# Full attention in a vision tower: side jobs at other chunks of a turn, and the last row's chain in another turn

**Profiler page.** How to read it: one execution, slowest core, us unless ns; L and a number is a source line. 1 busy time by engine, 2 the same in 40 slices (tenths; PEclk the granted TensorE clock), 3 DMA queues, 4 the chain that set the end, 5 groups by cost and what they waited for, 6 DMA issues and landing times. The chain is left out here.

```text
span 3756.8 us, 52174 instructions
## 1 busy us (share of the span) xinstructions
PE 2999.4 (80%) x18466; PEld 1440.6 (38%) x18467; DVE 2563.4 (68%) x4537; ACT 2123.2 (57%) x4316; POOL 681.2 (18%) x677
## 2 busy tenths in 40 slices
PE   4549999999999999965888888849996887671585
PEld 4324433433343344322333333323233764461453
DVE  3629999899999999966877778424442443393596
ACT  2129999899989889954565566613332230220342
POOL 0320111111111111212000000123441000105553
PEclk9979999999999999986899999969998898875898
DMA  2051111111211111112000000153324132370112
GB/s 51 1 129 24 23 23 32 34 23 29 49 34 23 23 34 23 23 31 82 9 7 14 11 10 7 38 116 73 74 63 113 41 67 53 90 167 18 35 31 62
DMA packets 125273, 168.25 MB, mean 45 GB/s; under 512 B 87993, under 2 KB 99642, under 8 KB 117074
## 3 DMA queue, kind: packets, MB, share of 16 engines
q1 hardware_dynamic: 110400, 153.63, 18.2%
q0 software_dynamic: 5248, 5.71, 0.6%
q10 hardware_dynamic: 9393, 5.88, 0.5%
HBM read 86.94 MB, written 40.19 MB: 34 GB/s over the span
## 5 line engine op out<-in xcount | busy, mean ns | idle before, releaser
L1131 DVE TENSOR_REDUCE att_NM<-att_ring 128x1 f32<-128x1024 f32 x1024 | 1183.2, 1219 | 101.9 <-PE att_ring L922 98.9
L999 ACT ACTIVATE att_ring<-att_ring,att_NM 128x1024 f32<-128x1024 f32 x1024 | 1114.0, 1088 | 115.3 <-DVE att_NM L1131 113.9
L920 PE MATMUL att_ring<-att_q,att_k 64*128 64x512 f32 x2048 | 1057.4, 626 | 66.7 <-ACT att_ring L999 35.5
L922 PE MATMUL att_ring<-att_q,att_k 64*128 64x512 f32 x2048 | 1057.5, 627 | 0.0
L920 PEld LDWEIGHTS att_ring<-att_q,att_k 64*128 64x128 f32 x2048 | 332.2, 187 | 686.1 <-ACT att_ring L999 479.5
L1677 DVE TENSOR_REDUCE gqa_NM<-gqa_ring 128x1 f32<-128x512 f32 (+3 forms) x640 | 350.7, 604 | 109.2 <-PE gqa_ring L1475 58.6
L1614 ACT ACTIVATE gqa_PT<-gqa_ring 128x512 f32<-128x512 f32 (+3 forms) x640 | 313.5, 542 | 158.9 <-PE gqa_ring L1498 94.2
L922 PEld LDWEIGHTS att_ring<-att_q,att_k 64*128 64x128 f32 x2048 | 332.0, 187 | 0.0
L2048 DVE TENSOR_TENSOR moe_hh<-moe_sg,moe_p 128x484 f32<-128x484 f32 x204 | 134.4, 659 | 200.1 <-ACT moe_sg L1985 200.1
L1475 PE MATMUL gqa_ring<-gqa_KS,gqa_QS 128*128 128x512 bf16 (+3 forms) x640 | 221.4, 377 | 50.9 <-ACT gqa_PT L1614 17.5
L1498 PE MATMUL gqa_ring<-gqa_QS,gqa_KS 128*128 128x512 bf16 (+3 forms) x640 | 223.2, 362 | 29.2 <-ACT gqa_PT L1614 20.4
(11 more groups left out here) (521 smaller groups left out, 4542.3 us busy)
## 6 DMA issues: line engine op xcount, KB each, us to landing
moe_xw<-route_weights SPq DMA_DIRECT2D x17, 968.0 KB, 7.2
att_k<-att_k SPq DMA_DIRECT2D x32, 512.2 KB, 7.1
att_q<-att_q SPq DMA_DIRECT2D x32, 512.2 KB, 7.8
n_T<-h SPq DMA_DIRECT2D x40, 192.0 KB, 4.2
by_freq<-stu_Yf SPq DMA_DIRECT2D x16, 320.0 KB
stu_YT<-by_freq SPq DMA_DIRECT2D x16, 320.0 KB, 5.4
moe_fs<-x_moe SPq DMA_DIRECT2D x4, 1028.5 KB, 10.5
sel_X<-in_x SPq DMA_DIRECT2D x4, 1024.0 KB
```

The source lines that it names most:

```text
L920: nc.tensor.matmul(to[0:TT, 0:512], lo[0:64, par, TT * t:TT * t + TT], mlo[0:64, par, CK * ck:CK * ck + 512], start=True, stop=True)
L922: nc.tensor.matmul(to[0:TT, 512:1024], hi[64:128, par, TT * t:TT * t + TT], mhi[64:128, par, CK * ck + 512:CK * ck + 1024], start=True, st ...
L999: nc.scalar.activation(to[0:TT, :], to[0:TT, :], ACT.Exp, bias=NM[0:TT, turn % 2, g, ck:ck + 1], accum_out=SS[0:TT, turn % 2, g, ck:ck + 1 ...
L1131: nc.vector.tensor_reduce(NM[0:TT, turn % 2, g, ck:ck + 1], slot("score", turn, n)[0:TT, :], AX.X, ALU.max, negate=True).then_inc(S["max_r ...
```

**Timings so far.**

- time, median of 3 runs (range): 3755.28 us (3754.47 to 3757.45)
- profiled execution: time, span: 3758.54 us, 3756.8 us
- TensorE (PE), VectorE (DVE), ScalarE (ACT) busy in the span: 80%, 68%, 57%
- L1131, maximum of a chunk, VectorE x1024: 1183.2 us, 1219 ns each; 101.9 us idle before
- L999, exponentials of a chunk, ScalarE x1024: 1114.0 us, 1088 ns each; 115.3 us idle before
- L999, read of the sum, ScalarE x1024: 197.5 us, 193 ns each

**Task.**

```python
b, n, d = x.shape
h = Wqkv.shape[1] // (3 * d)
qkv = x @ Wqkv + bqkv
q, k, v = jnp.reshape(qkv, (3, b, n, d, h))
score = jnp.einsum('bnqh,btqh->bnth', q, k) * d ** (-0.5)
attn = jax.nn.softmax(score, axis=1)
av = jnp.einsum('bnnh,bnqh->bnqh', attn, v)
out = av.reshape(b, n, d * h) @ W0 + b0
```

**Modification.** The twelve side jobs no longer come in three blocks. Value jobs stood behind chunks 2, 5, 8 and 11 and now stand behind 10, 22, 34 and 46. Projections stood behind 18 to 38 in steps of four and now stand behind 2, 6, 14, 18, 26 and 30. The two diagonal jobs move from 42 and 46 to 38 and 50. The last turn, which has no projections, has a table of its own. The last row's chain moves from the fourth turn of its sequence to the first turn of the next one, with other chunks; for the last sequence it stays in its last turn. Two tiles get a second buffer for that.

```diff
@@ -592,9 +592,9 @@
         pr = r.sb("pr", [128, NROW])
         ql = r.sb("ql", [128, 4])
         kl = r.sb("kl", [128, 2])
-        LS = r.sb("LS", [128, HP, 2, NT + 1])
+        LS = r.sb("LS", [128, 2, HP, 2, NT + 1])
         LE = r.sb("LE", [128, NG, NT + 1])
-        VL = r.sb("VL", [1, HP, 2, 64])
+        VL = r.sb("VL", [1, 2, HP, 2, 64])
         VP = r.sb("VP", [1, NG, 64])
         lm = r.sb("lm", [128, NG])
         lx = r.sb("lx", [NG, 1])
@@ -641,18 +641,27 @@
         DL = NVW + NPR
         NSIDE = NVW + NPR + NDL
 
+        side_full = {**{10 + 12 * j: j for j in range(NVW)}, **{n: NVW + i for i, n in enumerate((2, 6, 14, 18, 26, 30))},
+                     **{38 + 12 * j: DL + j for j in range(NDL)}}
+        side_end = {**{2 + 4 * j: j for j in range(NVW)}, **{38 + 12 * j: DL + j for j in range(NDL)}}
+        side_at = lambda turn: side_full if turn < NTURN - 1 else side_end
+
         def own(turn, j):
 
-            return NPR + NSIDE * turn + (j if turn < NTURN - 1 or j < NVW else j - NPR) + 1
-
-        VW_AT = {2 + 3 * j: j for j in range(NVW)}
-        PROJ_AT = {18 + 4 * j: NVW + j for j in range(NPR)}
-        DL_AT = {42 + 4 * j: DL + j for j in range(NDL)}
-        SIDE_AT = {**VW_AT, **PROJ_AT, **DL_AT}
+            table = side_at(turn)
+            return NPR + NSIDE * turn + [table[n] for n in sorted(table)].index(j) + 1
+
         TURN_AT = {53 + 5 * j: j for j in range(len(G))}
-        LAST_AT = {16 + 8 * j: j for j in range(4)}
-        LAST_OUT_AT = {14: 0, 18: 1, 26: 2, 30: 3, 34: 4, 42: 5}
-        LAST_EXP_AT = 28
+        LAST_AT = {8: 0, 16: 1, 24: 2, 32: 3}
+        LAST_OUT_AT = {4: 0, 10: 1, 18: 2, 20: 3, 26: 4, 34: 5}
+        LAST_EXP_AT = 19
+
+        def of_last(turn, n):
+
+            if turn == NTURN - 1:
+                return B - 1, n - 12
+            return (turn // HP - 1, n) if turn % HP == 0 and turn > 0 else (0, -1)
+
         JOIN_AT, WEIGHTS_AT, AT_AT = 4, 7, 10
         YADD_AT = {n + 2: j for n, j in TURN_AT.items()}
@@ -660,12 +669,13 @@
         for turn in range(NTURN):
             for n in range(PER):
                 jobs.append(("score", turn, n))
-                if n in SIDE_AT and (turn < NTURN - 1 or SIDE_AT[n] not in PROJ_AT.values()):
-                    jobs.append(("side", turn, SIDE_AT[n]))
+                if n in side_at(turn):
+                    jobs.append(("side", turn, side_at(turn)[n]))
                 if n in TURN_AT and turn % HP == 0 and turn > 0:
                     jobs.append(("turn", turn // HP - 1, TURN_AT[n]))
-                if n in LAST_AT and turn % HP == HP - 1:
-                    jobs.append(("last", turn // HP, LAST_AT[n]))
+                of, when = of_last(turn, n)
+                if when in LAST_AT:
+                    jobs.append(("last", of, LAST_AT[when]))
         jobs += [("turn", B - 1, j) for j in range(len(G))]
         number = {job: i for i, job in enumerate(jobs)}
@@ -744,7 +754,7 @@
 
             @block.gpsimd
             def _(pool):
-                nc.gpsimd.memset(LS[:, :, :, NT], -1e30).then_inc(S["zeroed_pool"], 1)
+                nc.gpsimd.memset(LS[:, :, :, :, NT].rearrange("p a c h -> p (a c) h"), -1e30).then_inc(S["zeroed_pool"], 1)
                 pool.wait_ge(S["zeroed_dve"], 6)
 
                 def products(turn):
@@ -921,12 +931,13 @@
                                          mlo[0:64, par, CK * ck:CK * ck + 512], start=True, stop=True)
                         nc.tensor.matmul(to[0:TT, 512:1024], hi[64:128, par, TT * t:TT * t + TT],
                                          mhi[64:128, par, CK * ck + 512:CK * ck + 1024], start=True, stop=True).then_inc(S["scores_ready"], 1)
-                        if n in SIDE_AT and (turn < NTURN - 1 or SIDE_AT[n] not in PROJ_AT.values()):
-                            side(turn, SIDE_AT[n])
+                        if n in side_at(turn):
+                            side(turn, side_at(turn)[n])
                         if n in TURN_AT and hp == 0 and b > 0:
                             turn_columns(b - 1, TURN_AT[n])
-                        if n in LAST_AT and hp == HP - 1:
-                            last_row(b, LAST_AT[n])
+                        of, when = of_last(turn, n)
+                        if when in LAST_AT:
+                            last_row(of, LAST_AT[when])
                 for j in range(len(G)):
                     turn_columns(B - 1, j)
@@ -998,12 +1009,13 @@
                         to = slot("score", turn, n)
                         nc.scalar.activation(to[0:TT, :], to[0:TT, :], ACT.Exp, bias=NM[0:TT, turn % 2, g, ck:ck + 1],
                                              accum_out=SS[0:TT, turn % 2, g, ck:ck + 1]).then_inc(S["exp_done"], 1)
-                        if n in SIDE_AT and (turn < NTURN - 1 or SIDE_AT[n] not in PROJ_AT.values()):
-                            side(turn, SIDE_AT[n])
+                        if n in side_at(turn):
+                            side(turn, side_at(turn)[n])
                         if n == WEIGHTS_AT and turn > 0:
                             weights(turn - 1)
-                        if n == LAST_EXP_AT and turn % HP == HP - 1:
-                            act.wait_ge(S["last_less"], turn // HP + 1)
+                        of, when = of_last(turn, n)
+                        if when == LAST_EXP_AT:
+                            act.wait_ge(S["last_less"], of + 1)
                             nc.scalar.activation(LE[:, :, :], LE[:, :, :], ACT.Exp).then_inc(S["last_exped"], 1)
                 weights(NTURN - 1)
@@ -1077,10 +1089,10 @@
 
                     hp, pP = turn % HP, slot("side", turn, j)
                     dve.wait_ge(S["side_done"], own(turn, j))
-                    ins = nc.vector.tensor_copy(LS[:, hp, :, 4 * j:4 * j + 4], pP[:, 512:520].rearrange("p (t h) -> p h t", h=2))
+                    ins = nc.vector.tensor_copy(LS[:, turn // HP % 2, hp, :, 4 * j:4 * j + 4], pP[:, 512:520].rearrange("p (t h) -> p h t", h=2))
                     if j == NVW - 1:
-                        nc.vector.tensor_copy(LS[0:1, hp, :, NT], pP[0:1, 520:522])
-                        ins = nc.vector.tensor_copy(VL[:, hp, :, :].rearrange("p h o -> p (h o)"), pP[0:1, 640:768])
+                        nc.vector.tensor_copy(LS[0:1, turn // HP % 2, hp, :, NT], pP[0:1, 520:522])
+                        ins = nc.vector.tensor_copy(VL[:, turn // HP % 2, hp, :, :].rearrange("p h o -> p (h o)"), pP[0:1, 640:768])
                     ins.then_inc(S["last_out"], 1)
 
                 def last_row(b, part):
@@ -1089,7 +1101,7 @@
                         ins.then_inc(S["last_made"], 1)
                         dve.wait_ge(S["last_made"], 7 * b + n)
 
-                    scores = LS[:, :, :, :].rearrange("p a h t -> p (a h) t")
+                    scores = LS[:, b % 2, :, :, :].rearrange("p a h t -> p (a h) t")
                     if part == 0:
                         if b == 0:
                             dve.wait_ge(S["zeroed_pool"], 1)
@@ -1112,7 +1124,7 @@
                         made(4, nc.vector.reciprocal(lr[:, :], slot("last", b, 2)[0:1, 0:NG]))
                         made(5, nc.vector.tensor_tensor(la[:, :], LE[0:1, :, NT], lr[:, :], ALU.mult))
                         wide = la[:, :].rearrange("p (g a) -> p g a", a=1).to_broadcast((1, NG, 64))
-                        made(6, nc.vector.tensor_tensor(VP[:, :, :], VL[:, :, :, :].rearrange("p a h o -> p (a h) o"), wide, ALU.mult))
+                        made(6, nc.vector.tensor_tensor(VP[:, :, :], VL[:, b % 2, :, :, :].rearrange("p a h o -> p (a h) o"), wide, ALU.mult))
                         made(7, nc.vector.tensor_reduce(accl[:, :], VP[:, :, :].rearrange("p g o -> p o g"), AX.X, ALU.add))
                     else:
                         dve.wait_ge(S["last_turned"], 4 * b + 4)
@@ -1130,12 +1142,13 @@
                         dve.wait_ge(S["scores_ready"], m + 1)
                         nc.vector.tensor_reduce(NM[0:TT, turn % 2, g, ck:ck + 1], slot("score", turn, n)[0:TT, :], AX.X, ALU.max,
                                                 negate=True).then_inc(S["max_ready"], 1)
-                        if n in VW_AT:
-                            last_scores(turn, VW_AT[n])
-                        if n in LAST_OUT_AT and hp == HP - 1:
-                            last_row(b, LAST_OUT_AT[n])
-                        if n in PROJ_AT and turn < NTURN - 1:
-                            j = PROJ_AT[n]
+                        j = side_at(turn)[n] if n in side_at(turn) else NSIDE
+                        if j < NVW:
+                            last_scores(turn, j)
+                        of, when = of_last(turn, n)
+                        if when in LAST_OUT_AT:
+                            last_row(of, LAST_OUT_AT[when])
+                        if NVW <= j < DL:
                             dve.wait_ge(S["side_done"], own(turn, j))
                             if j == NVW and turn > 0:
```

**After the run.** New time over old: 1.0028, so close to no change.

The median went from 3754.88 us to 3765.64 us over 14 runs each, ratio 1.0028, 95% interval 1.0020 to 1.0036, 10.76 us between the medians. The profiled execution took 3766.18 us, span 3764.4; the mean granted clock of TensorE was 0.916 of full speed in it and in the one before, so the clock does not part them. No chunk was added (x1024 in both).

The account below looks back on a forecast made before the run. VectorE was taken as the bound in the attention, so only its idle time could move. Value and diagonal jobs would give 0 to 7 us over 16 turns, the chain 0 to -3 us: 3751 us, range 3740 to 3763.

Parts of the forecast that it names:

- TensorE's absence, longer than the ring's lead: In the attention, TensorE is away at a value job longer than the ring's lead of about two chunks, leaving VectorE idle.
- one job at chunk 10: The value job behind chunk 10 of a plain turn, covered by the joining of sums, with a gap of 0 to 0.3 us.
- a gap does not come from crowding: The next turn's first value job, after 20 undisturbed chunks, still costs 0.88 us, so crowding was not held to cause gaps.
- three in the open at 0.88: After the change, three value jobs of a plain turn stand uncovered, each with a VectorE gap of 0.88 us.
- 2.6 to 2.9: Forecast sum in us of the value jobs' gaps in a plain turn after the change, against 2.86 before.
- The old second job's 0.76: VectorE's idle time in us behind the second value job of the third turn before the change, counted in the 2.86.
- The way to the other side: Strongest slower case: open gaps grow to 1.21 us behind projections four chunks ahead, 16 us, giving 3768 us; slower had chance 0.20.
- The second diagonal job's 0.2: VectorE's 0.20 us gap behind the second diagonal job, which might be given back as that job moves further from the first.
- The chain: The last row's chain: its new exponential wait against earlier maxima that free TensorE, together about 0 to -3 us.
- The new wait of the chain's sum for its exponentials: The chain's exponential now lies one chunk before VectorE wants it: a wait of perhaps 0.4 us, four times.

**Why the prediction was wrong.**

**Main cause.** A plain turn, one without the last row's chain and the output's columns, grew from 82.51 to 83.10 us. The change moved four side jobs a turn, which make value rows (value jobs) and take TensorE about 2 us each, away from VectorE's own extra work, the joining of the turn before (0.55 us after chunk 4, 1.07 us after chunk 10). While VectorE does that work, TensorE catches up and the job's gap, VectorE's idle time behind it, is hidden. In the old places it hid part of the second job's gap and all of the fourth's; in the new ones only most of the first's. Taking the cover away on both sides shows its size: with the joining moved behind the value jobs the old kernel's plain turn went from 82.51 to 84.13 us, with the weights (the 1.07 us) moved off the first value job the changed kernel's went from 83.10 to 84.10. So the old places had 1.62 us of cover and the new ones 1.00, and that difference is, to 0.03 us, the 0.59 us by which a plain turn grew. With the joining put ahead of two of the spread jobs the plain turn came back to 82.56 us.

**Why spreading gave nothing in return.** Without cover the two arrangements are equal to 0.03 us, but that is a balance. The traces show it in the lead, the time from a value job's start on TensorE to the end of VectorE's chunk ahead of it. It is 2.10 us in both kernels for the one job that stands at least twelve chunks behind any projection and any other value job. In the old places, uncovered, the other three stood three chunks behind a value job and had 1.89; in the new ones the other three stand four chunks behind a projection and have 1.79. Spreading took 0.21 us of crowding from three jobs, and the projections put 0.31 in its place. The difference, 3 x 0.10 = 0.30 us a turn, came back at the first diagonal job, which costs 0.91 instead of 1.21. No run moved the projections alone; an estimate from these leads is that spread value jobs out of their reach would save up to 0.9 us a turn (3 x 0.31).

**The sum of the 9.55 us in the attention.** The eight turns that are plain before and after gave 4.5 us. The three pairs of a fourth turn and the first one behind it gave 7.45 us. With the chain moved alone these pairs grew by only 0.1 us in its trace; with the jobs spread as well, the fourth turns lose 0.59 us each and the first ones 1.85 each (99.27 us against 97.42). So it is chain and spread jobs in one turn that cost. The first turn gave back 0.6 and the last 1.8.

**Right:** that TensorE's absence, longer than the ring's lead, makes the gap; that one job at chunk 10 is nearly covered (0.19 us, forecast 0 to 0.3). Half right: that a gap does not come from crowding; 0.88 us of it does not, but crowding cost 0.21 us of lead at each of three jobs.

**The step that failed:** "three in the open at 0.88". That was the gap of the first job of a turn, the shortest, in a rested ring. Measured in the new places: 1.31, 1.32 and 0.89, and 3.71 us a turn with the covered one, where 2.6 to 2.9 were forecast. Two things were left out at the second and third job, where the time from the end of one maximum to the start of the next is 1.48 us instead of the first job's 0.95: these jobs have ten products and take TensorE 2.10 us instead of 1.88 (0.22 us), and behind a projection the lead is 1.79 us instead of 2.10 (0.31 us). So the wait of VectorE's copy for the job was put at nothing in the new places, though the third job before had shown one of 0.32. The old second job's 0.76 was taken for its natural gap, though the joining at chunk 4 had shortened it; uncovered, it is 1.22.

**The way to the other side** was named: gaps of about 1.2 us because projections stand four chunks ahead, 0.33 us in each of three open jobs, and 3768 us. By the leads this was right in kind, 0.31 us in two of them; the last one, behind chunk 46, stands 16 chunks behind the last projection. It knew nothing of the longer jobs and the lost cover, so that its total came within 3 us of 3765.64 is in part luck. The second diagonal job's 0.2 stayed where it was expected to vanish.

**The chain** was forecast at 0 to -3 us. With it moved alone the kernel took 4.1 us more, interval 0.8 to 7.5, with only 0.4 of it in the attention of its trace; where the rest lies stays open. With the spread jobs the first turn of a later sequence grew further. In its VectorE timeline,

```profile
628.89 0.17 DVE L1092 COPY att_LS<-att_ring 128x8 f32<-128x8 f32 x1 [0.97 <-PE att_ring L870]
...
693.66 2.36 DVE L1143 TENSOR_REDUCE att_NM<-att_ring 128x1 f32<-128x1024 f32 x2 [1.72 <-PE att_ring L932]
```

the copy behind chunk 10 waits 0.97 instead of the 0.19 of a plain turn, and the chunk after the output's columns 1.72, where it had 0.96 before. This share is read from the trace; no run took it apart. The new wait of the chain's sum for its exponentials was 0.34 us in the three first turns, near the 0.4 forecast.

**What to carry to other kernels.**

Before side jobs are spread, look at what the slow engine does beside each of them: a job that seems to cost nothing may be hidden by that engine's own extra work, and "evenly" can mean "in the open". Look too at which job then stands just ahead: here spreading traded crowding for projections. Price a job in a new place by a turn in which it stands uncovered (here the first turn, which has no joining), and behind the jobs that it will have ahead of it, not by its cheapest example. Where several engines share a ring of slots, count the distance between jobs in slots, and move the filler work together with the jobs that need it.

**What the runs showed of the hardware.**

Matmul, maximum and exponential kept their durations (VectorE's maximum 1219 ns before, 1214 after), and most plain turns repeat within 0.02 us.

Not expected was that a small VectorE step can be held up by GpSimd. With the joining put ahead of two value jobs, a product of 1x8 numbers on VectorE took 1.98 us in three turns, and a scaling of 8x8 numbers 2.36 us in one. Everywhere else in the seven traces these steps took 0.15 and 0.22 us. Each time a GpSimd product was running when the step began, and the step ended within 0.02 us of it. VectorE's maxima begun beside GpSimd products in the same trace kept their 1.22 us. What the difference hangs on, no run here takes apart.

That value jobs three chunks apart and twelve chunks apart, both uncovered, give the same turn (84.13 and 84.10 us) belongs to this kernel: crowding in one, and projections less a cheaper diagonal job in the other, cost alike.
